# Two FFNs around an attention on eight cores: the first layer norm by halves, a null product moved into a wait, a power on POOL in the last layer norm

## The chip, the cores and the metric

The kernel runs on 8 cores of one Trainium2 chip. Each core takes its own share of the work and no core waits for another. The time is device microseconds of the slowest core. Engines: PE is TensorE (PEld its weight loads), DVE VectorE, ACT ScalarE, POOL GpSimd, SP SyncE.

## The reference

```python
x = x + 0.5 * ffn(layernorm(x))      # x: (4, 1024, 128)
x = x + attention(layernorm(x))      # 16 heads of 64, causal, ALiBi, 2 null keys and values a head
x = x + 0.5 * ffn(layernorm(x))

def ffn(x):                          # tokens in groups of 32; 32 experts x 4 sets, 32 wide
    logits = einsum('bntd,des->bntes', grouped, Wc) + bc + tie
    perm = logits == max(logits over the 32 tokens of a group)
    inner = relu(einsum('bnesd,esdf->bnesf', permuted, W1) + b1)
    result = einsum('bnesf,esdf->bnesd', inner, W2) + b2      # then sent back by perm
```

## The kernel before

A core holds 8 tiles of 128 tokens in the first FFN (its own tokens and the others that its queries look at) and works on its own 4 tiles from the attention's queries on. Each stage is a block of its own, with one hand-written instruction stream for each engine and semaphores between them; between blocks all engines meet.

A layer norm in `ffn` runs so: `bn_stats` and `bn_aggr` on DVE give mean and variance of every tile, `rsqrt` makes the inverse root of all tiles in eight dependent DVE instructions (a guess by integer arithmetic, then Newton steps), each behind a semaphore of the one before. DVE then normalises the first half of the tiles (L413), ACT the second half in two passes (centre L352, scale L357). PE turns the halves one after the other (L210), ACT copies them out of PSUM (L361), PE makes the logits (L215), and DVE the choice (L420 to L426). While DVE works on the root, PE runs products that nobody reads (`keep_clock`, L82): 20 at once and 4, 4 and 3 after three marks that DVE sets along the chain; in the last FFN 4, then 3, 3 and 2. These stand in PE's queue ahead of the transposes.

The first FFN's PE stream goes on with `chosen` (L222) and `gather` (L231), `first(j)` (L246, 64 matmuls each, four times) and `second(j)` (L261, 4 experts each, eight times), in the order first(0), first(1), fillers, second of block 0, first(2), second of block 1, first(3), second of blocks 2 and 3, then a filler and the transposes of the result (L295) and the way back (L302). One semaphore tells of W1, b1, W2 and b2 together, and PE waits for all four ahead of first(0). SP queues x, choice, small, the null keys, these four and the projection weights at the start, and w_out, w_qT and the distances once the first `second` has filled a bank (L1322 to L1324). POOL makes the attention's constants from the start on.

The attention's block begins with a layer norm by the same `rsqrt`, the turning of the null keys, and their product with the query weights (L950). ACT places the null values into a block-diagonal tile in sixteen small copies (L1052), half of them ahead of its scaling and half behind. PE runs 6 fillers ahead of the transposes of the normalised tokens (L956). From then on each engine follows a list: in PE's, the projections of pairs 0 and 1 stand first, then `NV.0`, which holds the product of the null values with w_out (L936) and twelve short products (L941 to L943), then projections QO2.2 and QX1.2, then `C0.0`, the transposes (L915) of the first pair's normalised queries, which DVE makes (L738) after the pair's norms. The lists are not changed.

Of the kernel before, what the change touches and what calls it, by code (L numbers as in the profile page):

```python
# [16 lines left out]
I32 = mybir.dt.int32  # L17
# [3 lines left out]
P = 128  # L21
# [11 lines left out]
def rsqrt(nc, dve, step, out, v, tmp, tmp2, mark=None):  # L33
# [12 lines left out]
    if mark is not None:  # L46
        dve.sem_inc(mark, 1)
# [4 lines left out]
    if mark is not None:  # L52
        dve.sem_inc(mark, 1)
# [31 lines left out]
def ffn(nc, x, tiles, ident, tie, weights, loaded, pre, hb, zeroed=None, opening=None, bn=None, bn_next=None, closing=None):  # L85
# [31 lines left out]
    with ExitStack() as ctx:  # L117
# [14 lines left out]
        tmp2 = sb("tmp2", [P, tiles])  # L132
        nm = sb("nm", [P, SIZE])
# [9 lines left out]
        mark = sem("mark")  # L143
        mean_ready = sem("mean_ready")
        nm_ready = sem("nm_ready")
        rstd_ready = sem("rstd_ready")
        z_centred = sem("z_centred")
# [44 lines left out]
        @block.gpsimd  # L192
        def _(pool):
            if opening:
                opening["gpsimd"](pool)
                opening["gpsimd_later"](pool)

        @block.tensor
        def _(pe):
            if opening:  # L200
                opening["tensor"](pe)
            keep_clock(nc, ident, ps[7][:, 0:P], 20 if opening else 4)
            for m, products in enumerate((4, 4, 3) if opening else (3, 3, 2)):
                pe.wait_ge(mark, m + 1)
                keep_clock(nc, ident, ps[7][:, 0:P], products)

            for q in range(PARTS):
                pe.wait_ge(z_ready[q], 1)
# [3 lines left out]
                if loaded and q == 0:  # L212
                    pe.wait_ge(loaded[0], 16)
# [59 lines left out]
            if loaded:  # L273
                pe.wait_ge(loaded[1], 4 * 16)
# [53 lines left out]
        def keep_results(dve, j):  # L328

            dve.wait_ge(r_full, j + 1)  # L330
# [16 lines left out]
        def _(act):  # L347
            if opening:
                opening["scalar"](act)
            act.wait_ge(nm_ready, 1)  # L350
            for t in range(SIZE, tiles):
                ins = nc.scalar.activation(z[:, t, :], x[:, t, :], ACT.Identity, bias=nm[:, t - SIZE:t - SIZE + 1])  # L352
            ins.then_inc(z_centred, 1)
            act.wait_ge(z_centred, 1)
            act.wait_ge(rstd_ready, 1)
            for t in range(SIZE, tiles):
                ins = nc.scalar.activation(z[:, t, :], z[:, t, :], ACT.Copy, scale=rstd[:, t:t + 1])  # L357
            ins.then_inc(z_ready[1], 1)
            for q in range(PARTS):
                act.wait_ge(zT_full, q + 1)  # L360
                nc.scalar.copy(zT[:, columns(q)], ps[Z_BANKS[q]][:, 0:SIZE * P]).then_inc(zT_ready, 1)  # L361

# [29 lines left out]
        def _(dve):  # L392
# [3 lines left out]
            if not measured:  # L396
                for t in range(tiles):
                    if opening and t % (tiles // 2) == 0:
                        opening["tokens"](dve, 2 * t // tiles)
                    ins = nc.vector.bn_stats(bn[:, t, :], x[:, t, :])  # L400
                ins.then_inc(step, 1)
                dve.wait_ge(step, 1).then_inc(step, -1)
            for t in range(tiles):
                ins = nc.vector.bn_aggr(mv[:, t, :], bn[:, t, :])
            ins.then_inc(mean_ready, 1)
            dve.wait_ge(mean_ready, 1).then_inc(mark, 1)
            nc.vector.tensor_scalar(var[:, :], mv[:, :, 1], EPS, None, ALU.add).then_inc(step, 1)
            nc.vector.tensor_scalar(nm[:, :], mv[:, part(1), 0], -1.0, None, ALU.mult).then_inc(nm_ready, 1)
            dve.wait_ge(step, 1).then_inc(step, -1)
            rsqrt(nc, dve, step, rstd[:, :], var[:, :], tmp[:, :], tmp2[:, :], mark)  # L410
            dve.sem_inc(rstd_ready, 1)
            for t in range(SIZE):
                ins = nc.vector.tensor_scalar(z[:, t, :], x[:, t, :], mv[:, t, 0:1], rstd[:, t:t + 1], ALU.subtract, ALU.mult)  # L413
            ins.then_inc(z_ready[0], 1)
            by_group = lambda a, q: a[:, columns(q)].rearrange("p (n t) -> p n t", t=GROUP)
            if loaded:
                dve.wait_ge(loaded[0], 16)
# [14 lines left out]
            if loaded:  # L432
                dve.wait_ge(loaded[1], 4 * 16)
# [125 lines left out]
def attention(nc, x, ident, small, wh, wl, dist, shared, bn, bn_next):  # L559
# [11 lines left out]
    with ExitStack() as ctx:  # L571
# [56 lines left out]
        nvb = prob[SLOTS - 1][:, 1, :].rearrange("p (m s c) -> p m s c", m=HP, s=4)  # L628
# [48 lines left out]
        null_turned = sem("null_turned")  # L677
        nullT_ready = sem("nullT_ready")
        null_out = sem("null_out")
# [116 lines left out]
        def _(pe):  # L796
# [155 lines left out]
            keep_clock(nc, ident, ring[spare][:, 0:P], 6)  # L952
# [7 lines left out]
            for s, pair in pe_order:  # L960
                if (s, pair) == (last_values, HP - 1):
# [3 lines left out]
                    nc.tensor.transpose(ring[k][:, 0:P], null_all[:, :, :], ident[:, :]).then_inc(null_turned, 1)  # L965
                run(s, pair)
                if (s, pair) == (last_values, HP - 1):
# [3 lines left out]
                    nc.tensor.matmul(ring[k][:, :], nullT[:, :], nvo[:, :, :], start=True, stop=True).then_inc(null_out, 1)  # L971
# [3 lines left out]
        def _(act):  # L975
# [65 lines left out]
            ins.then_inc(null_keys_ready, 1)  # L1041
            act.wait_ge(nm_ready, 1)
# [454 lines left out]
```

## Time and profile before

| | |
|---|---|
| time, median of 3 runs | 258.15 us (257.15 to 258.86) |
| the profiled execution's own time | 256.81 us |
| its span on the slowest core (7) | 255.0 us |
| spans of the eight cores | 250.3 to 255.0 us |
| PE busy on core 7 | 236.6 us, 93% of the span |

The profile is one execution. Times in it are counted from the span's start; what lies around the span is the 1.81 us between 255.0 and 256.81. PE is the engine that is busy longest, but it is so in each stage for other reasons, and the granted clock differs between cores.

### The profile page before, as it was taken

To read this page: it belongs to the slowest core of one execution; us is meant where nothing else is said; L and a number is where in the kernel's file an instruction comes from. 1 tells how busy PE (TensorE), PEld (TensorE's weight loads), DVE (VectorE), ACT (ScalarE), POOL (GpSimd) and SP (SyncE) were. 2 spreads that over 40 slices of the span, in tenths; PEclk is the share of its full clock that TensorE was granted. 3 is DMA by queue.
4 is the path that set the end of the run, shared out by engine and by line. 5 is a ranking of instruction groups with operands and counts; after the bars stand their busy time and mean duration, and the time that the engine had idled before them with its cause. 6 is when DMAs were issued, how large, how long until landed. Compare 5 with 4: busy or idle time off the path is not lost. (4 is left out here: it accounts for less than half of the span.)

```text
span 255.0 us, 7503 instructions; the slowest of 8 cores (250.3 to 255.0 us)
## 1 busy us (share of the span) xinstructions
PE 236.6 (93%) x2845; PEld 210.6 (83%) x2845; DVE 189.4 (74%) x523; ACT 160.1 (63%) x423; POOL 98.1 (38%) x261
## 2 busy tenths in 40 slices
PE   6988969899798999999999999999999999977995
PEld 6956868789786988989988988988979889765893
DVE  4466545857869789988969799788989798365443
ACT  2424853286567959948949948948948768314321
POOL 8701756100839466564147237549046001000000
PEclk9999979979989999999999999999999999999999
DMA  6998440000000000000000000000000000000001
GB/s 148 295 326 293 101 155 0 4 0 3 0 0 1 3 1 3 1 3 1 3 3 0 3 3 3 4 0 3 0 3 3 1 3 0 3 0 4 4 3 44
DMA packets 3220, 9.06 MB, mean 36 GB/s; under 512 B 496, under 2 KB 2416, under 8 KB 2800
## 3 DMA queue, kind: packets, MB, share of 16 engines
q1 hardware_dynamic: 3184, 8.58, 11.1%
q8 instruction: 23, 0.38, 0.6%
q14 instruction: 13, 0.11, 0.1%
HBM read 8.31 MB, written 0.26 MB: 34 GB/s over the span
## 5 line engine op out<-in xcount | busy, mean ns | idle before, releaser
L990 ACT ACTIVATE a_prob<-a_prob,a_neg_max 128x1024 f32<-128x1024 f32 (+3 forms) x64 | 53.3, 837 | 23.4 <-DVE a_neg_max L1118 23.4
L1118 DVE CUSTOM_DVE_ANT_0 a_prob<-a_ring,dist,a_null_min 128x512 f32<-128x512 f32 (+1 forms) x64 | 44.7, 740 | 8.1 <-PE a_ring L847 7.6
L855 PE MATMUL a_ring<-ident,a_prob 128*128 128x128 f32 x320 | 42.8, 275 | 0.0
L873 PE MATMUL a_outT<-a_probT,a_v 128*64 128x128 f32 x640 | 38.9, 275 | 0.0
L873 PEld LDWEIGHTS a_outT<-a_probT,a_v 128*64 128x64 f32 x640 | 34.6, 137 | 4.2 <-issue 3.2
L855 PEld LDWEIGHTS a_ring<-ident,a_prob 128*128 128x128 f32 x320 | 35.5, 140 | 2.9 <-issue 1.7
L762 POOL TENSOR_TENSOR a_square<-a_vectors 128x512 f32<-128x512 f32 x21 | 21.6, 1040 | 24.7 <-ACT a_vectors L1011 17.1
L983 ACT COPY a_probT<-a_ring 128x512 f32<-128x512 f32 (+1 forms) x56 | 27.7, 554 | 4.1 <-PE a_ring L855 3.9
L82 PE MATMUL f_ps<-ident 128*128 128x128 f32 x150 | 22.8, 306 | 4.1 <-POOL ident L1333 2.2
L82 PEld LDWEIGHTS f_ps<-ident 128*128 128x128 f32 x150 | 20.7, 216 | 5.7 <-POOL ident L1333 2.2
L904 PE MATMUL a_ring<-wh,a_xh 128*128 128x256 f32 (+2 forms) x72 | 24.5, 341 | 0.0
L1104 DVE COPY a_probT<-a_ring 128x512 f32<-128x512 f32 (+1 forms) x40 | 22.1, 575 | 2.9 <-PE a_ring L855 2.6
L738 POOL TENSOR_TENSOR a_unit<-a_vectors,a_rnorm 128x512 f32<-128x512 f32 x22 | 22.5, 1043 | 1.7 <-POOLq L68 1.1
L906 PE MATMUL a_ring<-wh,a_xl 128*128 128x256 f32 (+2 forms) x72 | 22.0, 306 | 0.0
L905 PE MATMUL a_ring<-wl,a_xh 128*128 128x256 f32 (+2 forms) x72 | 22.0, 306 | 0.0
L1118 DVE CUSTOM_DVE_ANT_0 a_prob<-a_ring,dist,a_half_min 128x512 f32<-128x512 f32 (+1 forms) x32 | 20.8, 672 | 1.3 <-PE a_ring L847 0.9
L843 PE MATMUL a_ring<-a_kh,a_qh 64*128 64x512 f32 (+1 forms) x96 | 19.9, 409 | 0.7 <-DVE a_neg_max L1118 0.5
L261 PE MATMUL f_ps<-hb,w 128*128 128x128 f32 x128 | 17.4, 295 | 3.0 <-issue 2.5
L261 PEld LDWEIGHTS f_ps<-hb,w 128*128 128x128 f32 x128 | 16.1, 206 | 3.6 <-issue 2.5
L847 PE MATMUL a_ring<-a_kh,a_ql 64*128 64x512 f32 (+1 forms) x96 | 17.3, 352 | 0.0
L845 PE MATMUL a_ring<-a_kl,a_qh 64*128 64x512 f32 (+1 forms) x96 | 17.3, 352 | 0.0
L339 DVE TENSOR_TENSOR f_R<-f_ps,b 128x256 f32<-128x256 f32 (+1 forms) x15 | 8.2, 550 | 11.5 <-PE f_ps L261 11.4
(183 smaller groups left out, 467.3 us busy)
## 6 DMA issues: line engine op xcount, KB each, us to landing
w<-in_W SPq DMA_DIRECT2D x2, 2048.0 KB, 12.4
w_all<-in_w_qkv SPq DMA_DIRECT2D x1, 1728.0 KB, 20.8
x<-in_x SPq DMA_DIRECT2D x2, 256.0 KB, 3.3
wo<-in_w_out SPq DMA_DIRECT2D x1, 512.0 KB, 5.2
wqT<-in_w_qT SPq DMA_DIRECT2D x1, 512.0 KB, 6.7
dist<-in_dist SPq DMA_DIRECT2D x1, 512.0 KB, 8.0
out_x<-x SPq DMA_DIRECT2D x2, 128.0 KB, 1.9
small<-in_small SPq DMA_DIRECT2D x1, 69.5 KB, 3.6
```

Of the source, the lines that this page charges most:

```text
L82: nc.tensor.matmul(out, ident[:, :], ident[:, :], start=True, stop=True)
L261: ins = nc.tensor.matmul(r_bank(j)[:, P * k:P * k + P], w2[:, e, :], h, start=True, stop=True)
L738: ops.tensor_tensor(unit[:, g, :, :, :], vectors[pair % 2][:, g, :, :, :], rnorm[:, g, :, :].unsqueeze(3).to_broadcast([P, 4, 2, DH]), ALU ...
L855: ins = nc.tensor.transpose(bank[:, P * (j % 4):P * (j % 4) + P], prob[t][:, h, P * j:P * j + P], ident[:, :])
L873: ins = nc.tensor.matmul(outT[own[h], P * t:P * t + P], v[pair % 3][:, j, own[h]], probT[t][:, h, P * j:P * j + P], start=(j == 0), stop=( ...
L904: nc.tensor.matmul(out, xh[:, c], high, start=True, stop=False)
L905: nc.tensor.matmul(out, xh[:, c], low, start=False, stop=False)
L906: ins = nc.tensor.matmul(out, xl[:, c], high, start=False, stop=True)
L983: nc.scalar.copy(probT[t][:, h, c:e], bank[:, 0:e - c]).then_inc(freed[k], 1)
L990: nc.scalar.activation(p, p, ACT.Exp, bias=neg_max[a][:, t, h:h + 1], scale=-1.0, accum_out=row_sum[a][:, t, h:h + 1]).then_inc(exp_done[t ...
L1104: nc.vector.tensor_copy(probT[t][:, h, c:e], bank[:, 0:e - c]).then_inc(freed[k], 1)
L1118: nc.vector.tensor_tensor_reduce(out=prob[t][:, h, first:end], in0=bank[:, 0:end - first], in1=dist[:, N - wide(t) + first:N - wide(t) + e ...
```

## The change

In `ffn`, where the statistics are not there yet (the first FFN): the eight tiles are normalised by halves. The steps of the root of each half stand as single calls (`rsqrt_step`), and the second half's statistics and steps are put between those of the first. Of each half, DVE normalises two tiles and ACT two. PE's fillers become 4 wide ones (512 columns), 10 narrow ones, and 2 after the first half's root; the three marks go. POOL starts on the attention's constants only once both roots are there. The loads have other semaphores: the choice with the small ones (three loads), W1 with b1, W2 with b2.

In the last FFN the root is one `ALU.pow` with exponent -0.5 on POOL; PE runs 4 fillers, 3 after the variance and 1 after the root.

In the attention the null values are placed by two ACT copies (into another tile, by an access pattern along the diagonal), right behind those of the null keys and ahead of ACT's centring; their product with w_out takes the place of the 6 fillers. Two semaphores of the last output become one.

```diff
+def rsqrt_step(nc, k, out, v, tmp, tmp2):
+    c = 3 / 8
+    if k == 0:
+        return nc.vector.tensor_scalar(out.bitcast(I32), v.bitcast(I32), -0.5, float(0x5F3759DF), ALU.mult, ALU.add)
...
+def keep_clock_wide(nc, ident, out, products):
+    for _ in range(products):
+        nc.tensor.matmul(out, ident[:, :], ident[:, :].unsqueeze(1).to_broadcast([P, 4, P]), start=True, stop=True)
...
         def _(pool):
+            if measured:
+                nc.gpsimd.memset(powers[:, :], -0.5).then_inc(powers_made, 1)
+                pool.wait_ge(powers_made, 1)
+                pool.wait_ge(var_ready, 1)
+                nc.gpsimd.tensor_tensor(rstd[:, :], var[:, :], powers[:, :], ALU.pow).then_inc(rstd_ready, 1)
             if opening:
                 opening["gpsimd"](pool)
+                pool.wait_ge(rstd_ready, PARTS)
                 opening["gpsimd_later"](pool)
...
-            keep_clock(nc, ident, ps[7][:, 0:P], 20 if opening else 4)
-            for m, products in enumerate((4, 4, 3) if opening else (3, 3, 2)):
-                pe.wait_ge(mark, m + 1)
-                keep_clock(nc, ident, ps[7][:, 0:P], products)
+            if opening:
+                keep_clock_wide(nc, ident, ps[7][:, :], 4)
+            keep_clock(nc, ident, ps[7][:, 0:P], 10 if opening else 4)
+            if measured:
+                pe.wait_ge(var_ready, 1)
+                keep_clock(nc, ident, ps[7][:, 0:P], 3)
+                pe.wait_ge(rstd_ready, 1)
+                keep_clock(nc, ident, ps[7][:, 0:P], 1)
+            else:
+                pe.wait_ge(rstd_ready, 1)
+                keep_clock(nc, ident, ps[7][:, 0:P], 2)
...
-                pe.wait_ge(z_ready[q], 1)
+                pe.wait_ge(z_ready[q], 1 if measured else 2)
...
+                if loaded and j == 0:
+                    pe.wait_ge(loaded[2], 2 * 16)
...
-                pe.wait_ge(loaded[1], 4 * 16)
+                pe.wait_ge(loaded[1], 2 * 16)
...
+                centre(SIZE // 2, SIZE // 2, 1).then_inc(z_centred, 1)
+                act.wait_ge(z_centred, 1)
+                scale(SIZE // 2, SIZE // 2, 1, 0)
+                centre(3 * SIZE // 2, SIZE // 2, 2).then_inc(z_centred, 1)
+                turned_tokens(0)
+                act.wait_ge(z_centred, 2)
+                scale(3 * SIZE // 2, SIZE // 2, 2, 1)
+                turned_tokens(1)
...
+                opening["tokens"](dve, 0)
+                measure(0, 0, SIZE)
+                aggregate_part(0)
+                variance(0)
+                root(0, 0)
+                root(0, 1)
+                root(0, 2)
+                opening["tokens"](dve, 1)
+                measure(1, 0, 2)
+                root(0, 3)
+                measure(1, 2, 2)
+                root(0, 4)
+                aggregate_part(1)
+                root(0, 5)
+                variance(1)
+                root(0, 6)
+                root(1, 0)
+                root(0, 7)
+                root(1, 1)
+                dve.wait_ge(rstd_ready, 1)
+                normalised(0, 0, 1)
+                root(1, 2)
+                normalised(0, 1, 1)
+                root(1, 3)
...
+                root(1, 7)
+                dve.wait_ge(rstd_ready, 2)
+                normalised(1, 0, 2)
...
             def null_part():
-                pe.wait_ge(nvb_ready, 1)
-                for m in range(HP):
-                    ins = nc.tensor.matmul(outT[:, 3 * P:4 * P], nvb[:, m, :, :], wo[:, m, :], start=(m == 0), stop=(m == HP - 1))
...
-            keep_clock(nc, ident, ring[spare][:, 0:P], 6)
+            pe.wait_ge(nvb_ready, 1)
+            for m in range(HP):
+                nc.tensor.matmul(outT[:, 3 * P:4 * P], nvb[:, m, :, :], wo[:, m, :], start=(m == 0), stop=(m == HP - 1))
...
+            act.wait_ge(nvb_zeroed, 1)
...
+            for h in range(2):
+                ins = nc.scalar.copy(nvb_diagonal[DH * h:DH * h + DH, :, :, 2 * h:2 * h + 2], values[DH * h:DH * h + DH, :, h, :].unsqueeze(2).to_broadcast([DH, HP, 4, 2]))
+            ins.then_inc(nvb_ready, 1)
...
-            for m in range(HP // 2, HP):
-                ins = place_values(m)
-            ins.then_inc(nvb_ready, 1)
```

## Rows read from the trace of the kernel before

**Rows 1.** Cores: span and mean granted clock; an undisturbed core and the slowest.

```profile
core 6: 250.3 us, clock 1.000
core 7: 255.0 us, clock 0.980
```

**Rows 2.** Core 7 by stretch: length, busy per engine, PEclk, DMA share, GB/s.

```profile
33.00:36.00 3.00, 0.54 (x5) 0.46 (x4) 0.95 (x2) 2.94 (x5) 0.10 (x1) 0.85 0.70 272
36.00:39.00 3.00, 3.00 (x18) 3.00 (x17) 0.89 (x2) 0.15 (x1) 2.77 (x1) 0.58 0.02 5
```

**Rows 3.** Timeline of core 7, first layer norm: start, length, engine, line, operation.

```profile
2.17 9.09 PE L82 MATMUL f_ps<-ident 128*128 128x128 f32 x55 [2.17 <-POOL ident L1333]
...
4.03 1.64 DVE L400 BATCH_NORM_STATS2 f_bn<-x 128x6 f32<-128x128 f32 x8 [2.07 <-DMA x<-in_x]
...
9.77 1.12 DVE L413 TENSOR_SCALAR f_z<-x,f_mv,f_rstd 128x128 f32<-128x128 f32 x4 [0.34 <-DVEq L39]
...
10.75 1.28 PE L82 MATMUL f_ps<-ident 128*128 128x128 f32 x10
...
11.87 0.60 PE L210 MATMUL f_ps<-ident,f_z 128*128 128x128 f32 x4
...
14.17 0.60 PE L210 MATMUL f_ps<-ident,f_z 128*128 128x128 f32 x4
```

**Rows 4.** Timeline of core 0, PE's weight loads from 28 us on.

```profile
28.73 0.39 PEld L246 LDWEIGHTS f_ps<-f_G,w 128*32 128x32 f32 x35 [0.78 <-issue]
29.16 1.86 PEld L261 LDWEIGHTS f_ps<-hb,w 128*128 128x128 f32 x16
31.14 0.65 PEld L246 LDWEIGHTS f_ps<-f_G,w 128*32 128x32 f32 x64
31.84 1.30 PEld L261 LDWEIGHTS f_ps<-hb,w 128*128 128x128 f32 x11
35.70 0.41 PEld L261 LDWEIGHTS f_ps<-hb,w 128*128 128x128 f32 x3 [2.55 <-issue]
```

**Rows 5.** The page: PE's matmuls and weight loads; the instruction queue's packets and bytes.

```profile
PE 236.6 (93%) x2845; PEld 210.6 (83%) x2845; DVE 189.4 (74%) x523; ACT 160.1 (63%) x423; POOL 98.1 (38%) x261
...
q8 instruction: 23, 0.38, 0.6%
```

**Rows 6.** Timeline of core 1, PE, from 35 us on.

```profile
35.01 2.62 PE L261 MATMUL f_ps<-hb,w 128*128 128x128 f32 x22 [2.08 <-issue]
...
38.14 2.84 PE L295 MATMUL f_ps<-ident,f_R 128*128 128x128 f32 x24 [0.29 <-DVE f_R L336]
```

**Rows 7.** Timeline of core 7, the same matmuls of PE.

```profile
35.71 3.95 PE L261 MATMUL f_ps<-hb,w 128*128 128x128 f32 x22 [2.46 <-issue]
```

**Rows 8.** Timeline of core 6, PE, from the attention's start to `C0.0`.

```profile
51.22 1.09 PE L956 MATMUL a_ring<-ident,a_prob 128*128 128x128 f32 x8 [0.78 <-DVE a_prob L1227]
...
59.83 1.95 PE L936 MATMUL a_outT<-wo,a_prob 128*128 128x128 f32 x16
...
65.92 0.66 PE L915 MATMUL a_ring<-ident,a_unit 128*128 128x128 f32 x4 [1.55 <-DVE a_unit L738]
```

**Rows 9.** Timeline of core 7, the last layer norm.

```profile
225.51 1.80 PE L82 MATMUL f_ps<-ident 128*128 128x128 f32 x14 [1.17 <-PEq L571]
226.04 0.17 DVE L407 TENSOR_SCALAR f_var<-f_mv 128x4 f32<-128x4 f32 x1
...
229.12 0.60 DVE L413 TENSOR_SCALAR f_z<-x,f_mv,f_rstd 128x128 f32<-128x128 f32 x2 [0.34 <-DVEq L39]
...
229.78 0.44 PE L210 MATMUL f_ps<-ident,f_z 128*128 128x128 f32 x2
```

**Rows 10.** Timeline of core 7, three small operations of POOL.

```profile
216.13 0.22 POOL L793 TENSOR_TENSOR a_null_all<-a_null_prob,a_rtotal 128x16 f32<-128x16 f32 x1 [0.32 <-DVE a_rtotal L1124]
...
23.80 0.18 POOL L58 TENSOR_SCALAR nr<-ns 64x1 int32<-64x1 int32 x1 [11.79 <-DVE ns L1373]
24.18 0.19 POOL L61 TENSOR_TENSOR nt<-nr 64x1 f32<-64x1 f32 x1 [0.19 <-POOLq L59]
```

More of the change, by code:

```diff
@@ L30, in own_tokens, with rsqrt @@
     return every[:, parity].ravel(), every[:, 1 - parity].ravel()
-def rsqrt(nc, dve, step, out, v, tmp, tmp2, mark=None):
+def rsqrt(nc, dve, step, out, v, tmp, tmp2):
     def done(ins):
@@ L132, in ffn @@
         tmp2 = sb("tmp2", [P, tiles])
+        powers = sb("powers", [P, tiles])
         nm = sb("nm", [P, SIZE])
@@ L142, in ffn @@
         step = sem("step")
-        mark = sem("mark")
-        mean_ready = sem("mean_ready")
+        if measured:
+            var_ready = sem("var_ready")
+            powers_made = sem("powers_made")
+            mean_ready = sem("mean_ready")
+        else:
+            chain = [sem(f"chain{q}") for q in range(PARTS)]
+        z_centred = sem("z_centred")
         nm_ready = sem("nm_ready")
         rstd_ready = sem("rstd_ready")
-        z_centred = sem("z_centred")
         z_ready = [sem(f"z_ready{q}") for q in range(PARTS)]
@@ L328, in keep_results @@
         def keep_results(dve, j):
+            if loaded and j == 0:
+                dve.wait_ge(loaded[2], 2 * 16)
             dve.wait_ge(r_full, j + 1)
@@ L394, in _ @@
                 opening["vector"](dve)
-            if not measured:
-                for t in range(tiles):
[L398 to L413, printed above, removed]
@@ L414, in _, with measure, aggregate_part @@
-            ins.then_inc(z_ready[0], 1)
+            def measure(q, first, count):
+                for t in range(SIZE * q + first, SIZE * q + first + count):
+                    ins = nc.vector.bn_stats(bn[:, t, :], x[:, t, :])
+                if first + count == SIZE:
+                    ins.then_inc(chain[q], 1)
+            def aggregate_part(q):
+                dve.wait_ge(chain[q], 1).then_inc(chain[q], -1)
+                for t in range(SIZE * q, SIZE * q + SIZE):
+                    ins = nc.vector.bn_aggr(mv[:, t, :], bn[:, t, :])
+                ins.then_inc(chain[q], 1)
@@ new lines, in variance, with root @@
+            def variance(q):
+                dve.wait_ge(chain[q], 1).then_inc(chain[q], -1)
+                nc.vector.tensor_scalar(var[:, part(q)], mv[:, part(q), 1], EPS, None, ALU.add).then_inc(chain[q], 1)
+                if q:
+                    dve.wait_ge(z_centred, q)
+                nc.vector.tensor_scalar(nm[:, :], mv[:, part(q), 0], -1.0, None, ALU.mult).then_inc(nm_ready, 1)
+            def root(q, k):
+                dve.wait_ge(chain[q], 1).then_inc(chain[q], -1)
+                rsqrt_step(nc, k, rstd[:, part(q)], var[:, part(q)], tmp[:, part(q)], tmp2[:, part(q)]).then_inc(rstd_ready if k == 7 else chain[q], 1)
@@ L970, in _ @@
                     pe.wait_ge(freed[k], fill_count[k])
-                    nc.tensor.matmul(ring[k][:, :], nullT[:, :], nvo[:, :, :], start=True, stop=True).then_inc(null_out, 1)
+                    nc.tensor.matmul(ring[k][:, :], nullT[:, :], nvo[:, :, :], start=True, stop=True).then_inc(null_last, 1)
             keep_clock(nc, ident, outT[:, 0:P], 7)
```

108 lines of the change are left out of this document (69 added, 39 removed).

## The prediction, made before the changed kernel ran

> **What bounds the kernel now.** I read the view of the cores first. A core whose clock was full all the time takes 250.3 us, the slowest 255.0 [rows 1]: part of the time that counts is not work but clock. The windows of core 7 show one such piece [rows 2]: from 33 to 36 us PE is busy for 0.54 of 3 us, the granted clock falls on the way (0.85) and is 0.58 in the three after. With the lower level at half of the upper, these shares are 0.9 and 2.5 us at 1.2 GHz, a spell of 3.4 us, which costs a PE that works through it 1.7 us. What the engine did before the fall was to wait.
>
> What for is the next question, since this wait is the largest single one in the opening. PE stops in the middle of `second` with "issue" named, that is, no semaphore: for 2.08 us on core 1 and 2.46 on core 7, 22 matmuls from the end of L261 on both [rows 6, 7]. Core 0 stops at that place as well, and once before, in first(2) [rows 4]. Between these two stops it has 35 + 16 + 64 + 11 = 126 weight loads, so 252 matmuls and loads and a few waits. The page has 2845 matmuls and as many loads, and an instruction queue that moved 23 packets, 0.38 MB [rows 5]: 247 of them a packet, and waits come on top. So PE's instructions come in blocks of about 256, and the stops are blocks that were late. I take it that a block is asked for when the one before it is entered: the late one then in first(2), at 28.73 on core 0, and it was there at 35.70, 7 us on [rows 4], with the three loads of L1322 to L1324 under way.
>
> The Trainium skill, "Runtime: NRT & Kernel Launch", section "Instruction fetch mechanics", has the same size (16 KiB, 256 instructions), and says that the cost of crossing a block is "mostly hidden". These rows differ from it where DMA is full: 2.08 to 2.46 us are not hidden. By that rule the stop would be something else and would stay, which is the first rival.
>
> **Part 1, the first layer norm by halves.** Before, statistics start at 4.03 us, z of the first half starts at 9.77 and is there at 10.89, but PE's transposes wait until 11.87, behind its own fillers (the last ten from 10.75) [rows 3]. So the fillers are late by 1.0 us, and behind them the root. The new order puts the first half's root ahead of the rest: 4 statistics (0.82, half of the 1.64), four aggregations, and eight steps at about 0.32 each (variance, eight steps and a hand-over take 3.08, from 226.04 to 229.12 [rows 9]), with the second half's statistics, aggregations and two steps, about 1.5 us, half of it in the gaps between the steps. I get z of the first half, two tiles on each engine, at about 9.8. The fillers shrink from 31 products to an equal of 28 (4 wide ones count 16, 10 and 2 narrow). At the old rate (62 matmuls until 12.03 us, 9.86 us) they end at 11.1; if the clock comes up as before while the wide ones run, at 10.3. So the transposes go from 11.87 to between 10.3 and 11.1; I take 1.3 us earlier, the ends being 0.8 and 1.6. The second half's root ends some 2 us behind the first and is hidden: its transposes came 2.3 us behind the first half's before (11.87 and 14.17), with a copy and the logits between. This covers DVE's second chain of eight steps too, 2.6 us, behind which stands only the choice of the first half, which waits for those logits; without the cover it would be on the path. POOL's constants, held back to about 11 us, have 11.79 idle us behind them [rows 10].
>
> The split of the loads asks less of first(0) than before, so I cost it at nothing; that the choice's wait now takes in two small loads behind it costs nothing while they land ahead of the transposes.
>
> **What is late next: the blocks.** A block that is asked for while DMA is full takes its time, however early PE is: up to the 7 us above. The fillers are 15 products fewer, each two matmuls and two loads, so every later boundary moves 60 instructions down the program. The point where a block is asked for moves down too, and PE comes to it 1.3 us earlier. These two cancel for the asking, but not for the need: the blocks that begin in first(1) and first(2) are needed up to 1.3 us earlier and asked for at about the same moments. I expect stops of up to 1.5 us in all there (core 0's 0.78 is one that there is already [rows 4]), and take 0.5 back. The wait for ACT's relu ahead of `second` hides the first of them in part.
>
> The boundary at the eleventh matmul of L261 moves 30 matmuls down, behind the other 22 and two of a filler into the second tile of the transposes L295. On core 1 that is at least 38.14 - 35.01 = 3.1 us of PE's time later. PE came to the stop at 35.01 - 2.08 = 32.9 and would be there at 32.9 - 0.8 + 3.1 = 35.2; the block, asked for no later and behind loads that start earlier too, was there at 35.01 [rows 6]. So the stop of 2.08 to 2.46 us goes but for some 0.2 on a core like 7 [rows 6, 7]: I take 2.4, the bounds 0 (it moves with the program) and 2.5. What is late next is DVE's last sums ahead of L295, 0.29 us [rows 6], as before. Part 1 in all: 1.3 - 0.5 + 2.4 = 3.2 us.
>
> **Part 2, the null values' product.** PE's queue loses 16 matmuls, 1.95 us, at L936 [rows 8]. But 4 us later PE stands 1.55 us for `C0.0`, whose input DVE makes, at the end of a chain from the pair's norms that has no part in this product. PE will only stand longer: 3.5 us. The saving is 0, and the cover that is lost is PE's own: a wait of this length is like those ahead of the fall of the clock in rows 2, so from -1.7 (one spell) to +0.3. In the wait at the start 16 matmuls stand for 12 fillers, four more at 1.95 / 16 = 0.12 us, 0.5 in all, and 0.78 us were idle behind the fillers [rows 8]: hidden at the full clock, not quite at the half, where the four take 1.0. ACT's copies become two instead of sixteen, off the path, as pair 0's last projection on PE and not ACT sets when the norms begin.
>
> **Part 3, the power on POOL.** In the last layer norm z starts 3.08 us behind the variance (226.04 to 229.12) and the transposes at 229.78 [rows 9]. Then: variance there at 226.2, one POOL operation, z. No row shows a power on POOL. The nearest is a product of 128x16 numbers in 0.22 us [rows 10]; the cost below is that, above it is open, and I take 0.6. Then z starts at 226.9 and ends at 227.5. PE's fillers are 16 matmuls instead of 24: from 225.51, 1.80 us for 14 and 0.25 for two more, until 227.6. The transposes start there instead of at 229.78: 2.2 us, of which POOL could take 0.1 more before it counts, and each microsecond beyond that counts in full. Behind it the chain of waits goes PE, ACT, DVE to the last store without another wait, so all of this is seen at the end.
>
> **Sum.** 3.2 + 0 + 2.2 = 5.4 us of the profiled execution's 256.81, which was 1.3 under the median of the runs; off that median, 258.15 - 5.4 = 252.75, say 252.7. The clock spells I leave as they are: the one behind the stop should go on core 7, one ahead of `C0.0` may come on others.
>
> **Rivals.** First: the stop stays, because it isn't a late block or because the block is late wherever it is. Then 0.8 + 2.2 = 3.0 us are left: 255.15. For it speaks that every core has it; against it that the stops of core 0 stand one block apart [rows 4, 5]. Second: the spell behind the stop goes and none comes for it, another 1.7 us: 251.0. For it speaks that the slowest core sets the time and had this spell [rows 1, 2], against it the longer wait of part 2. Third, slower: POOL makes the power in many passes. One dependent POOL step takes 0.38 us, wait included [rows 10]; against a break-even of 2.8 us for part 3 alone (0.6 + 2.2), the power would have to take 6.0, sixteen passes, to eat part 1 too, and with 24 (9.1 us) the time is 258.15 + 3.1 = 261.3. Nothing in the profile speaks for it but that no row excludes it.
>
> **How the numbers follow.** The forecast has 0.60 (its own range 251.5 to 255.3: at one end 1.6 + 2.5 + 2.2 and 0.3 of part 2, at the other 0.8 - 1.5 + 2.2 and a power of 1.5 us), the first rival 0.18, the second 0.15, the third 0.05; 0.02 is left. The range holds the forecast, the second rival with a part 1 at its better end, and the first rival: 249.9 to 255.9. A measurement of this kernel tells 1%, 2.6 us, from no change. Below 255.57 are the forecast, the second rival and most of the first: 0.84 faster, 0.11 the same, 0.05 slower.
>
> **What would show it.** Transposes L210 at 10.3 to 11.1 us on core 7; a short stop or two in L246; no stop in L261, and L295 some 3 us earlier than before; the attention's block 3 us earlier; PE's wait ahead of `C0.0` at 3 us or more, with `C0.0` no earlier against the block's start; in the last FFN one POOL operation of under 1 us, and z within 1.5 us of the variance. I am wrong if L261 still stops, if the power takes over 1 us, or if the clock falls on more cores than it did.

## The result, and where the time went

The changed kernel takes 254.27 us (median; 253.38 to 256.57 us), the kernel before in the same runs 257.65: ratio 0.988, interval 0.983 to 0.993, which is 3.1 us of 258. (One run of the changed kernel, 282.18 us, was disturbed and is left out, as are the disturbed runs of the experiments; with it the median is 255.42, the 255.4 of the expectations below.) The forecast was 252.7 with a range of 249.9 to 255.9: the time lies inside, in its upper half, and the sum of 5.4 us came out at 3.1. The profiled execution took 254.27 us.

When PE reaches the same points of the program, in us from the span's start, first as medians of the eight cores, then for the slowest core of each execution (7 before, 5 after):

| PE's first instruction of | before | after | core 7 before | core 5 after |
|---|---|---|---|---|
| transposes of the first layer norm | 11.96 | 10.75 | 11.87 | 11.12 |
| `second` of the first FFN | 26.11 | 27.12 | 26.52 | 27.80 |
| transposes of its results | 38.29 | 36.85 | 40.17 | 37.52 |
| attention | 46.59 | 45.28 | 48.48 | 45.83 |
| `C0.0` | 67.68 | 65.95 | 69.09 | 66.53 |
| scores | 71.47 | 71.45 | 74.45 | 73.08 |
| last output product | 219.31 | 219.30 | 222.32 | 220.97 |
| transposes of the last FFN | 226.79 | 224.97 | 229.78 | 226.64 |
| end of the span | 252.02 | 250.35 | 255.01 | 252.22 |

The opening gains 1.2 us, loses 2.2 in first(0) and first(1), gains 2.5 in `second`; all of what is left is lost between `C0.0` and the scores; the last FFN gains 1.8.

Cores of the changed kernel, the fastest and the slowest (answers to [rows 1]):

```profile
core 4: 248.8 us, clock 0.986
core 5: 252.2 us, clock 0.980
```

No core is at the full clock for the whole span now; two were before (5 and 6), and core 1 nearly (0.998). Core 7 in the stretch of [rows 2]:

```profile
33.00:36.00 3.00, 2.71 (x24) 2.49 (x23) 2.29 (x5) 2.67 (x4) 0.21 (x1) 1.00 0.04 10
36.00:39.00 3.00, 3.00 (x32) 2.66 (x32) 1.78 (x4) 1.76 (x3) 3.00 (x1) 1.00 0.00 0
```

PE is busy and its clock is full: the stop and the spell behind it are gone. Timeline of core 7 in the first layer norm (answers to [rows 3]); z of the first half is there at 9.68 on DVE, the fillers end at 10.76 at the latest, and the transposes start behind them:

```profile
7.92 2.84 PE L102 MATMUL f_ps<-ident 128*128 128x128 f32 x24
9.34 0.34 DVE L491 TENSOR_SCALAR f_z<-x,f_mv,f_rstd 128x128 f32<-128x128 f32 x1
10.60 0.60 PE L248 MATMUL f_ps<-ident,f_z 128*128 128x128 f32 x4
```

Core 5, first(0) and first(1), the place to which the stop has gone:

```profile
22.48 0.90 PE L284 MATMUL f_ps<-f_G,w 128*32 128x32 f32 x83 [0.18 <-DVE f_G L366]
26.27 0.60 PE L284 MATMUL f_ps<-f_G,w 128*32 128x32 f32 x45 [2.89 <-issue]
```

All eight cores stop there, after the 83rd product, for 2.0 to 3.3 us, again with "issue" and no semaphore. (Stops are counted from here on from one product's start to the next one's, some 0.2 us more than the idle time in a row's brackets.) Core 1 behind it has none in `second` (L301, the former L261), and L335 waits only for DVE, as in [rows 6]:

```profile
32.01 3.94 PE L301 MATMUL f_ps<-hb,w 128*128 128x128 f32 x32
...
36.47 2.84 PE L335 MATMUL f_ps<-ident,f_R 128*128 128x128 f32 x24 [0.29 <-DVE f_R L378]
```

The instruction blocks are as long as before (answers to [rows 5]): 50 matmuls and 50 loads fewer, one block fewer.

```profile
PE 233.3 (92%) x2795; PEld 204.3 (81%) x2795; DVE 189.3 (75%) x525; ACT 158.2 (63%) x409; POOL 100.0 (40%) x263
q8 instruction: 22, 0.36, 0.6%
```

The attention of core 5 (answers to [rows 8]). The null values' product (L1074) takes 3.49 us instead of 1.95; ahead of `C0.0` (L1038) PE stands 3.36 us instead of 1.55, and its four transposes take 1.12 instead of 0.66:

```profile
46.57 1.95 PE L1070 MATMUL a_ring<-a_null_keys,wqT 128*128 128x4 f32 x16 [0.44 <-ACT a_null_keys L1162]
48.38 3.49 PE L1074 MATMUL a_outT<-wo,a_probT 128*128 128x128 f32 x16
...
66.54 1.12 PE L1038 MATMUL a_ring<-ident,a_unit 128*128 128x128 f32 x4 [3.36 <-DVE a_unit L861]
```

Its windows show the clock: the granted share, the third number from the right, is at half in both places.

```profile
49.00:52.00 3.00, 3.00 (x16) 3.00 (x16) 1.49 (x7) 1.47 (x5) 0.00 (x0) 0.50 0.01 3
64.00:67.00 3.00, 0.46 (x2) 0.46 (x3) 2.61 (x4) 0.48 (x2) 2.22 (x4) 0.79 0.01 3
67.00:70.00 3.00, 3.00 (x16) 3.00 (x15) 2.45 (x4) 1.21 (x4) 0.46 (x3) 0.50 0.00 0
```

From `C0.0` to the scores PE has no other wait, so it pays there: 5.50 us (median) instead of 3.79.

The last layer norm of core 5 (answers to [rows 9]): one POOL operation of 1.04 us, z 1.40 us behind the variance instead of 3.08, and PE's transposes wait for z, no longer for fillers.

```profile
224.58 0.17 DVE L500 TENSOR_SCALAR f_var<-f_mv 128x4 f32<-128x4 f32 x1
224.90 1.04 POOL L223 TENSOR_TENSOR f_rstd<-f_var,f_powers 128x4 f32<-128x4 f32 x1 [0.67 <-DVE f_var L500]
225.98 0.60 DVE L504 TENSOR_SCALAR f_z<-x,f_mv,f_rstd 128x128 f32<-128x128 f32 x2 [1.16 <-POOL f_rstd L223]
226.64 0.44 PE L248 MATMUL f_ps<-ident,f_z 128*128 128x128 f32 x2 [0.15 <-DVE f_z L504]
```

### The profile page after: what moved, and what is told of

It reads as the page before. It is cut to its first block and busy times, and to the rows that moved or that the text cites. A ratio compares the mean times of both kernels' runs of the same rounds, so it can differ in the third digit from the quotient of the medians.

```text
span 252.2 us, 7389 instructions; the slowest of 8 cores (248.8 to 252.2 us)
## 1 busy us (share of the span) xinstructions
PE 233.3 (92%) x2795; PEld 204.3 (81%) x2795; DVE 189.3 (75%) x525; ACT 158.2 (63%) x409; POOL 100.0 (40%) x263
## 5 line engine op out<-in xcount | busy, mean ns | idle before, releaser
L1027 PE MATMUL a_ring<-wh,a_xh 128*128 128x256 f32 (+2 forms) x72 | 25.1, 349 | 0.0
L1038 PE MATMUL a_ring<-ident,a_unit 128*128 128x128 f32 x96 | 15.2, 292 | 3.4 <-DVE a_unit L861 3.4
L446 ACT ACTIVATE hb<-f_raw 32x256 f32<-32x256 f32 (+1 forms) x25 | 9.1, 364 | 11.7 <-DVE f_raw L563 11.5
L301 PE MATMUL f_ps<-hb,w 128*128 128x128 f32 x128 | 15.9, 280 | 0.2 <-ACT hb L446 0.2
L102 PE MATMUL f_ps<-ident 128*128 128x128 f32 x104 | 14.6, 282 | 1.2 <-PEq L693 1.2
L1251 DVE SCALAR_TENSOR_TENSOR x<-a_ring,a_rtotal,x 128x128 f32<-128x128 f32 x56 | 15.7, 341 | 0.0
```

What stands on the lines that cost most here:

```text
L301: ins = nc.tensor.matmul(r_bank(j)[:, P * k:P * k + P], w2[:, e, :], h, start=True, stop=True)
L1027: nc.tensor.matmul(out, xh[:, c], high, start=True, stop=False)
```

## Experiments

Ratios are to the kernel before, run on the same chip beside each. The opening's stops differ from one execution to the next, so stretches are compared as medians of the eight cores of the profiled execution.

### Part 2: what the longer wait costs

Part 2 alone undone:

```
             for m in range(HP): ... wqT, null_keys ...
-            pe.wait_ge(nvb_ready, 1)
-            for m in range(HP): ... nvb, wo ...
+            keep_clock(nc, ident, ring[spare][:, 0:P], 6)
...
             def null_part():
+                pe.wait_ge(nvb_ready, 1)
+                for m in range(HP): ... nvb, wo ...
```

> The changed kernel with part 2 alone undone: the sixteen products of the null values stand ahead of C0.0 again, and six fillers in their old place. Theory A (part 2 costs what the wider wait costs in clock): PE idles about 1.6 us ahead of C0.0, the stretch from C0.0 to S0.0 is 3.8 us again on at least five cores, C0.0 itself starts within 0.3 us of where it does in the changed kernel, and the time is about 1.5 us lower (253.9). Theory B (part 2 saves what it takes off PE's path, 1.8 us of products): C0.0 starts about 1 us later and the time is 1 us higher (256.4). Theory C, the prediction's own term: nothing, 255.4 within 0.4.

Measured: 253.2 us, 0.981 (0.978 to 0.985). By the two ratios the kernel is 0.7% faster without part 2 than with it, though the ends of the intervals overlap. In the stretches that part 2 touches (attention's start to scores) it takes 25.4 us instead of 26.2; the rest of the difference lies in the opening, which the edit doesn't touch. On core 7 PE stands as long as before ahead of `C0.0`, at the full clock:

```profile
63.26 0.66 PE L1038 MATMUL a_ring<-ident,a_unit 128*128 128x128 f32 x4 [1.56 <-DVE a_unit L861]
```

But only three cores, not five, take 3.8 us from there to the scores; the other five still have a spell. So theory A has the sign and not the whole size.

The wait of part 2 left as it is, and filled:

```
                     k, bank = fill_bank(s, pair)
+                    if g == 0 and pair == 0:
+                        keep_clock(nc, ident, bank[:, 0:P], 14)
+                    pe.wait_ge(normed[g], pair + 1)
```

> The changed kernel with 14 narrow filler matmuls put into C0.0's own bank ahead of its wait; nothing else differs. Theory A: the change empties PE for 3.36 us ahead of C0.0, the clock falls to 1.2 GHz and PE, which has no other wait from C0.0 to S0.0, loses 1.7 us there. Then the fillers (14 x 0.11 = 1.5 us) leave 1.8 us of the wait, near the 1.55 us of the kernel before; the stretch from C0.0 to S0.0 goes from 5.5 us (median of the cores) back to about 3.8, the spells at 64 to 68 us go on most cores, and the time is about 1.5 us under that of the changed kernel (253.9 against 255.4). Theory B: the spell has another cause (what PE did from 46 us on, or the time since the last one): the stretch stays at 5 to 5.5 us and the time at 255.4 within 0.4.

Measured: 253.98 us, 0.987 (0.983 to 0.991). A filler is two passes of PE, so the 14 are 28, 3 us and not 1.5: they fill the wait but for 0.2 us. `C0.0` to the scores takes 3.79 us, and no core has a spell there: theory A. The time is hardly better all the same. Core 0, at `C0.0` and in the last FFN:

```profile
63.97 0.66 PE L1040 MATMUL a_ring<-ident,a_unit 128*128 128x128 f32 x4 [0.23 <-DVE a_unit L861]
...
228.76 1.26 PE L284 MATMUL f_ps<-f_G,w 128*32 128x32 f32 x123 [0.32 <-DVE f_G L366]
232.14 0.26 PE L284 MATMUL f_ps<-f_G,w 128*32 128x32 f32 x5 [2.12 <-issue]
```

All cores stop 2.1 to 2.7 us there; from the last FFN's transposes to the end it is 27.6 us instead of 25.4. The 56 instructions have moved the blocks. Here nothing else is transferred, so the fetch can be seen by itself; the transfer rates of core 0 in 40 slices of 0.35 us from 222 us on:

```profile
GB/s 0 0 0 0 0 0 0 0 0 0 0 0 0 0 0 0 0 0 0 0 0 0 47 0 0 0 0 0 0 0 0 0 47 0 0 0 0 0 0 0
DMA packets 2, 0.03 MB, mean 2 GB/s; under 512 B 0, under 2 KB 0, under 8 KB 0
```

Counting PE's instructions, it enters the block ahead of the late one at 227.7 us; the packet starts 2.0 us later, in slice 23 (229.70 to 230.05), and PE goes on 2.4 us behind that: 4.4 us (4.2 to 4.75 on the cores). The 256 instructions between, gather and first products, took PE 2.1.

The same with few instructions:

```
-                        keep_clock(nc, ident, bank[:, 0:P], 14)
+                        keep_clock_wide(nc, ident, bank[:, :], 2)
```

> The changed kernel with two wide fillers (four passes of 512 columns, about 0.55 us each) ahead of C0.0 in place of nothing; the run with 14 narrow ones had 28 passes there. Theory A: the narrow ones removed the spell (C0.0 to S0.0 from 5.5 to 3.8 us), and what they gained was lost in the last FFN, where their 56 instructions had moved a block's border to just ahead of its first products (a stop of 2.1 to 2.7 us there on every core). With 8 instructions only the border stays in the transposes or the second products: the last FFN takes 25.4 us again from its transposes to the end instead of 27.6, the spell still goes on most cores, ratio 0.982. Theory B: the last FFN's loss has another cause, or two wide fillers do not hold the clock: ratio 0.987 or above.

Measured: 251.62 us, 0.977 (0.973 to 0.980), under what was expected. Core 0 at `C0.0` and in the last FFN:

```profile
61.13 1.88 PE L96 MATMUL a_ring<-ident 128*128 128x512 f32 x4
64.64 0.66 PE L1040 MATMUL a_ring<-ident,a_unit 128*128 128x128 f32 x4 [1.64 <-DVE a_unit L861]
...
229.40 1.31 PE L284 MATMUL f_ps<-f_G,w 128*32 128x32 f32 x128 [0.32 <-DVE f_G L366]
```

3.79 us from `C0.0` to the scores on all cores, 25.5 us from the last transposes to the end. So the spell came from the wait, and the loss of the run before from the block. Not all of the gain is the filler's: of the 2.4 us by which the medians of the two profiled executions end apart, 1.7 lie between the attention's start and the scores, and 0.8 in the opening, which the edit doesn't touch.

### Part 1: the stop that moved

Part 1 alone (parts 2 and 3 undone; the edit of part 2 as above, and in the last FFN the chain on DVE with its marks):

> The changed kernel with parts 2 and 3 undone: the null values' product ahead of C0.0, and the chain on DVE with its marks in the last FFN. Only part 1 is left. The prediction's term for part 1 was 3.2 us: 254.6, ratio 0.988. By the medians of the two profiled executions part 1 has gained only 1.3 us by the opening of the attention (46.6 to 45.3), as the stop in first(1) took back what the stop in L261 gave: 256.5, ratio 0.995. The run with part 2 undone, where the attention opened at 44.1, speaks for about 2.5 us: ratio 0.990.

Measured: 254.87 us, 0.988 (0.984 to 0.991), 3.2 us. The attention opens at 44.0 us, 2.6 earlier than before. Core 5 in first(1):

```profile
24.12 0.60 PE L284 MATMUL f_ps<-f_G,w 128*32 128x32 f32 x45 [0.96 <-issue]
```

The stop there is 1.0 to 2.5 us over the cores. The figure for the time isn't clean: this program's blocks fall so that the last FFN stops 1.9 to 2.5 us on every core (26.7 us from its transposes to the end).

PE's count of instructions put back to that of before, 60 more ahead of first(0):

```
                 keep_clock_wide(nc, ident, ps[7][:, :], 4)
+                for _ in range(19):
+                    nc.tensor.matmul(ps[7][:, 0:4], ident[:, :], ident[:, 0:4], start=True, stop=True)
-            keep_clock(nc, ident, ps[7][:, 0:P], 10 if opening else 4)
+            keep_clock(nc, ident, ps[7][:, 0:P], 6 if opening else 4)
```

> The changed kernel with 19 products of four columns more and 4 fillers fewer in the first FFN's waits, so that PE's program is as many instructions long ahead of the products as in the kernel before. Theory A: PE's stops come every 256 instructions, and the change, 60 instructions shorter there, has moved the long stop out of L261 into first(1). Then the stop of 2.0 to 3.3 us in first(1) shrinks to under 0.6 on most cores, a stop of about 2 us is back in the transposes of the results, the stretch from second() to the result transposes is 12.2 us again instead of 9.7, and the time is that of the changed kernel within 0.7 us. Theory B: the stop in first(1) belongs to what is done there (full transfers, the second half's start), not to a count: it stays at 2 to 3 us and the later one stays away.

Measured: 266.1 us, 1.030. The time says nothing on the theories: the 38 short passes took 4.3 us, the clock was at 0.50 from 14 to 18 us on core 0, and the last FFN takes 30.5 us from its transposes to the end instead of 25.4, with a stop of 2.2 to 2.9 us in its first products on every core (below) and the clock down behind it. The place of the stop in the opening does. Core 0, first(0) and first(1), then `second`, then the last FFN:

```profile
27.52 1.31 PE L286 MATMUL f_ps<-f_G,w 128*32 128x32 f32 x128 [0.18 <-DVE f_G L368]
...
39.51 2.89 PE L303 MATMUL f_ps<-hb,w 128*128 128x128 f32 x15 [2.51 <-issue]
...
244.91 0.34 PE L286 MATMUL f_ps<-f_G,w 128*32 128x32 f32 x8 [2.61 <-issue]
```

All 128 products run through (at most 0.5 us of a stop on any core), and every core stops 1.4 to 3.6 us in `second` again. Theory A: it goes by the count. (A expected the stop in the transposes of the results; it came in `second`, where it was before.)

The load of w_qkv behind the first FFN's loads:

```
-            sp.dma_start(w_all[:, :, :, :], d["w_qkv"]).then_inc(qkv_loaded, 16)
         def load_later(sp):
+            sp.dma_start(w_all[:, :, :, :], d["w_qkv"]).then_inc(qkv_loaded, 16)
...
+            act.wait_ge(qkv_loaded, 16)
+            copy_high(0)
             copy_high(1)
```

> The changed kernel with the load of w_qkv issued behind the first FFN's loads (with the second half's), and the two copies that use it moved behind. The instructions of PE are the same. Theory A: the stop in first(1) is long because PE's next block is fetched while the transfers stand full. With the large load out of the way the stop falls from 2.0 to 3.3 us to under 1 us, second() starts about 2 us earlier (25.2 instead of 27.1), and the time is 1 to 2 us under 255.4, unless the attention then waits for the weights (its first projection would start at 53.5 or later). Theory B: the block costs its 2 to 3 us whatever else is transferred, as it is asked for too late: no change of the stop, 255.4 within 0.5, or slower if the weights come late.

Measured: 254.67 us, 0.989 (0.986 to 0.992), no change. The stop is gone on seven cores and 1.5 us on core 0, `second` starts at 25.1, the result transposes at 34.9, 2 us earlier each. Then it is lost. Core 0, PE and ACT:

```profile
39.65 0.42 PE L342 MATMUL f_ps<-f_Rt,f_permT 128*32 128x128 f32 x8 [1.70 <-ACT f_Rt L386]
```

```profile
35.95 3.17 ACT L1514 CAST wh<-w_all 128x1536 fp32r<-128x1536 f32 x2 [2.82 <-DMA w_all<-in_w_qkv]
39.02 2.26 ACT L386 COPY f_Rt<-f_ps 128x512 f32<-128x512 f32 x4
```

The copies wait on ACT for the late weights, and behind them in its queue the evictions on which PE waits. Theory A for the stop, and the exception that it named for the time.

The load held back only until the FFN's weights are there:

```
+            sp.wait_ge(second_loaded, 2 * 16)
             sp.dma_start(w_all[:, :, :, :], d["w_qkv"]).then_inc(qkv_loaded, 16)
```

> The changed kernel with one wait added: SyncE issues the load of w_qkv only when the first FFN's own weights have landed; no instruction of PE and no copy is moved. Theory A: full transfers delay the fetch of PE's next block (from PE's crossing of the block's border to PE's going on behind it 6.2 to 7.5 us in the changed kernel, against 4.1 to 4.4 in the last FFN, where nothing else is transferred), and that is the stop in first(1). Then the stop is under 1 us on most cores, second() starts at 25.2 instead of 27.1, and as the weights still land by about 28.5, ahead of the copies that use them, the attention opens about 1.5 us earlier too (43.8 instead of 45.3) and the time is 253.9. Theory B: the weights come too late all the same; the copies on ACT hold back the evictions of the first FFN's results and give the gain back, as with the load moved further (attention at 45.0, time 254.7). Theory C: the stop stays.

Measured: 256.26 us, 0.993 (0.990 to 0.995): slower than the changed kernel. The stop in first(1) is gone on every core and `second` starts at 24.6, but the weights land at 28.3 to 31.8 us and not by 28.5. Core 0, ACT and PE:

```profile
31.38 1.47 ACT L1513 CAST wh<-w_all 128x1536 fp32r<-128x1536 f32 x1 [5.13 <-DMA w_all<-in_w_qkv]
```

```profile
22.28 1.31 PE L284 MATMUL f_ps<-f_G,w 128*32 128x32 f32 x128 [0.18 <-DVE f_G L366]
...
30.68 0.26 PE L284 MATMUL f_ps<-f_G,w 128*32 128x32 f32 x6 [2.96 <-issue]
```

Theory B, and with it the next block late on every core, 1.0 to 3.2 us in first(2), now beside the transfer that was moved.

What these four show together: PE enters the block ahead of the one in first(1) at 18.4 us both before and after (medians). Before, the fetch starts 2.5 us behind that, after 4.5, with w_qkv out of the way 1.7 to 1.8 (medians); from the fetch's start to PE going on it is 2.2 to 3.6 us at the stops, mostly 2.4. PE needs 5.4 us through that block before and 4.4 after. So 5.4 covered 2.5 + 2.4, and 4.4 doesn't cover 4.5 + 2.4: a stop of 2.5 us. Why the fetch starts 2 us later than before, at transfers as full, no run has shown. A part of it belongs to the execution: in the others with the same opening and w_qkv in its place the medians are 3.3 to 3.9 us, with stops of 1.4 to 2.0, and the kernel before with part 3 alone, whose opening is unchanged, has 3.5.

That these are blocks the traces show by the count: PE's first instruction behind the stop in first(1) is number 443 of its matmuls, loads and semaphore instructions, counted from 0; the one behind the stop in `second` stands 2 x 256 further on, in the kernel before as well as with the count put back; and the one behind the stops in the last FFN 19 x 256 further on, within one instruction, in the three runs with long stops there.

### Part 3: the power alone

The kernel before with part 3 (the edit is the diff's, for the last FFN):

> The kernel before with part 3 alone: the power on POOL in the last FFN, its fillers cut to what that leaves. From the trace of the changed kernel the stretch from PE's last output product to the last FFN's transposes falls by 1.8 us (7.48 to 5.67), of which 1.04 us are the power itself, so 256.0 against 257.8, ratio 0.993. The prediction's own term was 2.2 us (ratio 0.9915). The runs with parts undone give 1.6 us by subtraction (0.9814 without part 2, 0.9875 without parts 2 and 3). Rival: another block border in the last FFN takes it back (a stop of PE there of 1 us or more): ratio 0.997 or above.

Measured: 256.39 us, 0.997 (0.994 to 0.9995), a gain of 0.8 us (0.1 to 1.4). Core 0:

```profile
221.72 0.17 DVE L419 TENSOR_SCALAR f_var<-f_mv 128x4 f32<-128x4 f32 x1
221.97 1.05 POOL L198 TENSOR_TENSOR f_rstd<-f_var,f_powers 128x4 f32<-128x4 f32 x1 [0.60 <-DVE f_var L419]
223.05 0.60 DVE L430 TENSOR_SCALAR f_z<-x,f_mv,f_rstd 128x128 f32<-128x128 f32 x2 [1.09 <-POOL f_rstd L198]
```

The stretch to the last transposes falls from 7.48 to 5.60 us as expected, no block stops behind it, and yet the time gains less than the 1.9 us of that stretch: the rival's ratio, without the stop that was to cause it. In the profiled execution the attention opens 0.6 us later than before, though nothing was edited ahead of it: four cores stop over 1 us in first(1), where before it was at most 0.55. Whether that is chance is open.

### Versions

A first one: part 2 undone, the load of w_qkv held back, the attention's inverse root on POOL, four wide fillers between the four-column products.

> A version meant to beat both: the changed kernel with part 2 undone, the load of w_qkv held back as in the run with that alone, the attention's inverse root as a power on POOL too, and, in place of the six narrow fillers ahead of the attention's transposes, four wide ones between the sixteen four-column products ahead of them. Expected against the run with part 2 undone (ratio 0.981): 1 us from the stop in first(1), up to 1.6 us from the power (2.95 us of chain on DVE become about 1.3), 0.5 us if PE's clock now holds at 47 us: 250.5, ratio 0.970. If the power only uncovers PE's own work ahead of the transposes (four-column products and fillers up to 49.0 us), 0.5 us less; if a block's border falls badly again, 2 us more.

Measured: 255.75 us, 0.995 (0.991 to 0.999). The load costs what it cost alone (attention at 46.9 us), and PE reaches the attention's transposes 6.0 us behind its opening, on its wide fillers, 1.1 us each; z was there after 4. But no core has a spell at 47 us. The power takes 1.67 us for 128x8 numbers.

The second: no change of the load, one wide filler in place of four, one ahead of `C0.0`.

```
+            nc.gpsimd.memset(powers[:, :], -0.5).then_inc(pool_step, 1)
+            pool.wait_ge(pool_step, 1).then_inc(pool_step, -1)
+            pool.wait_ge(nm_ready, 1)
+            nc.gpsimd.tensor_tensor(rstd[:, :], var[:, :], powers[:, :], ALU.pow).then_inc(rstd_ready, 1)
...
+                if m == HP // 2:
+                    keep_clock_wide(nc, ident, ring[spare][:, :], 1)
```

> The changed kernel with part 2 undone, the attention's inverse root on POOL (1.67 us there in the trace with it), one wide filler among the four-column products instead of the six narrow ones behind them, and one wide filler ahead of C0.0. In the run with part 2 undone PE reaches the attention's transposes 5.1 us after its opening, on fillers at 1.2 GHz; DVE's normalised tokens are then ready 4.0 us after it, and PE's own work ahead (products 1.95 and the wide filler 1.1) ends after 3.6. Expected: transposes 4.1 us after the opening, C0.0 to S0.0 at 3.8 on at least six cores (median 4.7 with part 2 undone), together 1.5 to 1.9 us under the run with part 2 undone: 251.5 by a kernel before of 258, ratio 0.975. Against it: without the narrow fillers the clock may fall oftener, which costs 1.7 us again: 0.981.

Measured: 251.62 us, 0.976 (0.971 to 0.981). The transposes come 4.1 us behind the opening and `C0.0` to the scores takes 3.8 on all cores, as expected; but the clock falls at 47 us on all cores, so that the first projection starts 4.2 us behind the transposes instead of 2.2.

The third, with 12 instructions more in the first wait, aimed at the stop in first(1):

> The kernel of the run before with one wide filler fewer and four narrow ones more in the first wait of the first FFN: 12 instructions of PE more, at the same length of work. Theory A: the stop in first(1) depends on when PE crosses the border 256 instructions ahead of it. In the changed kernel that one falls on the first instruction behind a wait, so that PE crosses it only at 18.4 us; 12 instructions more put the border ahead of that wait (crossed 1 to 2 us earlier), the stop falls from about 1.4 us to under 0.6 on most cores, and the time is about 1 us under the run before it. Theory B: the fetch is held back by the full transfers until 20 to 22 us whatever PE does: the same stop, the same time within 0.5 us; or a border falls badly later (last FFN over 26 us): slower by 0.5 to 2 us.

Measured: 252.89 us, 0.980 (0.976 to 0.985), and the stop is 0.9 to 3.1 us. The border is crossed 0.3 us earlier, not 1 to 2: the edit didn't do what it was made for, so the run doesn't decide between its theories.

The fourth, the second one with two wide fillers between the four-column products:

> The kernel that undoes part 2, puts the attention's inverse root on POOL and holds a wide filler ahead of C0.0 (ratio 0.976), with two wide fillers between the four-column products in place of one. In that run PE's clock fell to 1.2 GHz at about 47 to 54 us on all cores, and from the attention's transposes to the first projection it took 4.0 us on most cores instead of 2.2; with four wide fillers (another run) it did not fall at 47 us on any core, but the fillers ended 2 us after the tokens were ready. Theory A: two hold the clock; they end about 0.4 us after the tokens, and 1.8 us come back: ratio 0.970. Theory B: two do not hold it on most cores: ratio 0.976 to 0.979.

Measured: 251.97 us against 258.73 in the same runs, 0.973 (0.970 to 0.977), the lowest ratio of all, though not clear of the 0.976 and 0.977 above. At 47 us three cores hold the full clock and five don't, between the two theories; windows of core 5, and of core 0, which doesn't hold it:

```profile
46.00:49.00 3.00, 3.00 (x23) 2.48 (x22) 1.31 (x5) 2.30 (x8) 0.45 (x1) 1.00 0.01 3
49.00:52.00 3.00, 3.00 (x29) 3.00 (x28) 2.22 (x5) 2.08 (x6) 0.00 (x0) 1.00 0.00 0
```

```profile
46.00:49.00 3.00, 3.00 (x14) 2.00 (x14) 1.11 (x4) 2.81 (x10) 1.58 (x1) 0.77 0.03 8
49.00:52.00 3.00, 3.00 (x14) 2.48 (x13) 0.19 (x1) 0.61 (x2) 0.00 (x0) 0.50 0.00 0
```

## Why the prediction was right, and where it missed

- **First transposes**, forecast at 10.3 to 11.1 us on core 7: 10.60 there, 9.84 to 11.12 over the cores. Right, and waiting for fillers as it said.
- **The stop in L261**, 2.4 us: gone on all cores, and the spell behind it on core 7 too. Right, and for the reason given, blocks counted in instructions; the first rival falls with the run that put the count back. The second had half: that spell went, others came.
- **The give-back in first(1) and first(2)**, taken at 0.5 us, up to 1.5: this is the first term that was mis-sized. The stop was 2.0 to 3.3 us in the profiled execution and 0.2 to 3 in other runs with the same opening. That the asking would stay and the need move up by 1.0 to 1.3 us was right (18.4 us in both; 5.4 and 4.4 us through the block). The step that failed is that the fetch would come as early behind the asking as before: it came 2 us later in the profiled execution, and 0.8 to 1.5 in others with the same opening. And the 0.5 was too small even without that: with the 3.5 us that the unchanged opening showed in another execution, and 2.4 more until PE goes on, a block that lasts 4.4 leaves a stop of 1.5 us (an estimate from these figures). Part 1 gave 1.3 us at the attention's opening in the profiled execution and 2.6 in the run with it alone, against 3.2.
- **Part 2**, taken at 0 with bounds of -1.7 and +0.3: the lower bound was met in the median, with 1.3 to 2.8 us lost on the eight cores behind `C0.0`. The prediction had PE's wait (3.36 us against its 3.5) and the danger, and left the spells as they were; that is the step that failed, and the second term. The wait filled, the 1.7 us came back. The four more products at the start, hidden by its account, lost 0.66 us, at half the clock.
- **Part 3**, 2.2 us with 0.6 for the power: the power took 1.04, the third term; the stretch gave 1.8 to 1.9. In the time of the kernel with part 3 alone only 0.1 to 1.4 is seen. The third rival's passes did not come.
- **Sum.** Of the forecast's own signs of an error, two came: the power over 1 us, and the clock down on more cores. The worse end of the forecast's own range, 255.3, left out the -1.7 us that part 2's bounds had; with it that end is 257.0. The profiled medians add up as 1.3 - 1.3 + 1.8, with 0.15 lost behind, to 1.7 us; the slowest core, which sets the time, gained 2.8, as core 7 had lost more than others to stop and spell.

The Trainium skill, "Runtime: NRT & Kernel Launch", section "Instruction fetch mechanics", calls the crossing of a 256-instruction block "mostly hidden", and has the sequencer fetch the next block while the current one runs. The traces agree with the block's size and with the fetch ahead. Hidden is a block here only if PE needs longer for the one ahead than the fetch does: 4.4 us in the run where nothing else was transferred, 6.2 to 7.8 at the long stops of the kernels before and after, beside full transfers, and 5 to 8 at the stops of all the openings with w_qkv in its place.

## What to carry to other kernels

Where short matmuls follow each other, find the block borders (256 instructions of the engine), and ask of each how long the engine takes for the block ahead and what is transferred meanwhile; an edit anywhere ahead, even of fillers, moves all of them. Work taken off a busy engine ahead of a wait lengthens that wait, and on TensorE the price can be the clock behind it: fill such a wait with few wide products rather than many narrow ones. A load that is moved out of a busy stretch is paid for by the first instruction on any queue that waits for it, and by all that stands behind it.

## What the runs showed that was not expected

- The clock fell while PE was busy: on core 5 of the changed kernel PE goes from sixteen products of four columns straight into L1074 (46.57 to 51.87 us, no idle time between, two waits of 0.4 us ahead), and it was at 0.50 from 49 us on. In the versions, with part 2 undone and the attention's root on POOL, no core kept it with one wide filler between those products, three of eight with two, all of them with four, in one execution each; the kernel before kept it on four cores with none. Which of the products and waits made it fall is not shown.
- A block's fetch costs a stop of 2.1 to 2.7 us also where nothing else is transferred.
- A power on POOL takes 1.04 us for 128x4 numbers and 1.67 for 128x8, where a product of 128x16 took 0.22 [rows 10].
